# A two-layer cross network with an MLP on one core: who rounds which tile, and where a 39-matmul product is dealt

**Profile.** One profiled execution on the slowest core, in us unless ns is written; L12 is line 12 of the kernel. 1 busy time (PEld: TensorE's weight loads), 2 busy tenths in 40 slices (PEclk: granted clock), 3 DMA queues, 4 the chain that ended last, 5 costly groups with the idle time before them and its releaser, 6 DMA issues.

```text
span 235.8 us, 5020 instructions
## 1 busy us (share of the span) xinstructions
PE 208.8 (89%) x1857; PEld 166.4 (71%) x1857; DVE 156.0 (66%) x313; ACT 156.6 (66%) x302; POOL 122.9 (52%) x119
## 2 busy tenths in 40 slices
PE   4399799999789999996899999953989999999996
PEld 4388366676479976764786888843776788887995
DVE  3969899889757477998678664742586765562101
ACT  3895898779775477797769765843478775762201
POOL 4777777777777777778777777781000000000000
PEclk9859999999999999999999999995899999999999
DMA  4992029730000000000000000000000000000000
GB/s 130 219 276 55 8 63 289 197 95 7 8 7 8 8 8 8 7 6 4 8 11 6 7 10 6 8 4 3 0 3 0 6 0 0 3 0 0 3 3 0
DMA packets 8220, 8.75 MB, mean 37 GB/s; under 512 B 2951, under 2 KB 5804, under 8 KB 8196
## 3 DMA queue, kind: packets, MB, share of 16 engines
q1 hardware_dynamic: 4516, 7.48, 11.7%
q0 software_dynamic: 3680, 0.95, 3.9%
HBM read 8.42 MB, written 0.00 MB: 36 GB/s over the span
## 4 chain that ended last, share of the span: by engine, by line
POOL 50%; PE 27%; issue 18%; ACT 2%; DMA 1%; POOLq 1%; DVE 0%; ACTq 0%
POOL emb L415 50%; PE turn_bank L518 8%; PE x_bank L463 3%; PE g_bank L496 3%; PE pair_bank L440 2%; PE x_bank L465 2%; PE x_bank L466 2%; PE turn_bank L556 2%; PE turn_bank L529 2%; PE x_bank L478 1%; DMA ids_sb<-ids 1%; POOLq L88 1%; PE pair_bank L529 1%; ACT x1h L1020 1%; ACT prod_hi L1005 1%
## 5 line engine op out<-in xcount | busy, mean ns | idle before, releaser
L415 POOL DMA_INDIRECT emb<-tbl,ids_sb x115 | 122.7, 1067 | 37.2 <-issue 34.7
L1000 ACT ACTIVATE prod<-pair_bank 128x512 f32<-128x512 f32 (+1 forms) x112 | 66.0, 602 | 40.4 <-PE pair_bank L440 39.0
L840 DVE TENSOR_TENSOR prod_lo<-prod,prod_hi 128x512 fp32r<-128x512 f32 x96 | 63.9, 686 | 2.7
L463 PE MATMUL x_bank<-prod_hi,pair_w_hi 128*128 128x512 f32 (+1 forms) x112 | 63.6, 568 | 1.6 <-DVE prod_lo L840 1.4
L440 PE MATMUL pair_bank<-x,sel 117*128 117x512 bf16 (+1 forms) x112 | 42.8, 386 | 1.9 <-DVE x L815 1.6
L518 PE MATMUL turn_bank<-g_sb,w_sb 128*128 128x128 f32 x312 | 41.7, 277 | 0.0
L518 PEld LDWEIGHTS turn_bank<-g_sb,w_sb 128*128 128x128 f32 x312 | 39.4, 191 | 2.1
L1005 ACT ACTIVATE prod_hi<-prod 128x512 fp32r<-128x512 f32 x64 | 40.2, 628 | 0.1
L465 PE MATMUL x_bank<-prod_lo,pair_w_hi 128*128 128x512 f32 x96 | 38.0, 396 | 0.0
L466 PE MATMUL x_bank<-prod_hi,pair_w_lo 128*128 128x512 f32 x96 | 37.9, 395 | 0.0
L830 DVE CAST prod_hi<-prod 128x512 fp32r<-128x512 f32 x48 | 20.9, 436 | 23.6 <-ACT prod L1000 23.5
(11 more groups left out here) (143 smaller groups left out, 280.9 us busy)
## 6 DMA issues: line engine op xcount, KB each, us to landing
emb<-tbl,ids_sb POOLq DMA_INDIRECT x115, 2.4
tab<-small SPq DMA_DIRECT2D x2, 560.0 KB
wt<-w_top SPq DMA_DIRECT2D x2, 512.0 KB
tab<-small SPq DMA_DIRECT2D x1, 504.0 KB
wa<-pair_w_a SPq DMA_DIRECT2D x1, 448.0 KB, 7.1
wb<-pair_w_b SPq DMA_DIRECT2D x1, 448.0 KB, 7.6
wtd<-w_dense SPq DMA_DIRECT2D x1, 256.0 KB
dense_sb<-dense_t SPq DMA_DIRECT2D x1, 256.0 KB
```

Source lines behind the costliest of these rows:

```text
L415: pool.indirect_dma_start(out=emb[:, at:at + D], out_offset=None, in_=tables[f], in_offset=bass.IndirectOffsetOnAxis(ap=ids_sb[:, c * M + ...
L463: mm = pe.matmul(x1_banks[k % 2][:, :], pair_w_hi[p, t, :], hi(n), start=(t == 0), stop=(t == FULL))
L840: dve.tensor_tensor(lo(n), prod[rows, n % RING, :], prod_hi[rows, n % RING2, :], ALU.subtract).then_inc(lo_done, 1)
L1000: act.activation(prod[0:ROWS[t], n % RING, :], pair_bank[n % 2][0:ROWS[t], :], ACT.Square).then_inc(sq_done, 1)
```

**Starting point.**

| what | value |
|---|---|
| time, median of 3 runs | 239.24 us (239.17 to 239.38) |
| time of the profiled execution, and its span | 237.58 us, 235.8 us |
| PE (matmul) busy | 208.8 us, 89% |
| VectorE, ScalarE busy | 156.0 us, 156.6 us (66% each) |
| GpSimd busy | 122.9 us, 52%, nothing after slice 28 of 40 |
| GpSimd indirect DMAs (L415) | 115, mean 1067 ns, the last starts at 159.4 us |
| Square on ScalarE (L1000) | 112, mean 602 ns |
| rounding on ScalarE (L1005), 128 rows | 64, mean 628 ns |
| rounding on VectorE (L830) | 48, mean 436 ns |
| remainder on VectorE (L840), 128 rows | 96, mean 686 ns |
| layer 2 matmuls (L518), two records each | 312 records, mean 277 ns |
| the chain that ended last, by engine | GpSimd 50%, PE 27%, issue 18%, ScalarE 2% |
| granted TensorE clock, 155 to 163 and 163 to 171 us | 0.82, 0.76 |
| the same, 171 to 236 us | 1.00 |

**Task.**

```python
# e: (512, 39, 16), row ids[b, f] of each of 39 tables (1,000 to 125,000 rows of 16 floats)
e = jnp.stack([tbl_0[ids[:, 0]], ..., tbl_38[ids[:, 38]]], axis=1)
x0, xk, outs = e, e, []
for W in (W0, W1):                                # (39*39, 128) and (39*128, 128)
    Wr = W.reshape(39, xk.shape[1], 128)
    xk = jnp.einsum('bid,bjd,ijh->bhd', x0, xk, Wr)
    outs.append(xk)
z = jnp.sum(jnp.concatenate(outs, axis=1), axis=-1)      # (512, 256)
h = jnp.concatenate([z, dense_ctx], axis=1)
h = jnp.maximum(h @ W_top1 + b_top1, 0.0)                # 272 -> 512
h = jnp.maximum(h @ W_top2 + b_top2, 0.0)                # 512 -> 256
y = h @ W_top3                                           # 256 -> 1
```

**Change tried.** VectorE rounds tiles 1, 2, 4 and 5 of each block instead of 1, 3 and 5; ScalarE rounds 0, 3 and 6 instead of 0, 2, 4 and 6. In chunks 2 and 3 the 39 matmuls of layer 2 go three by three into tiles 14 to 26 of the chunk's 28 before; after, two or three each into tiles 12 to 27.

```diff
-DVE_ROUNDS = (1, 3, 5)
+DVE_ROUNDS = (1, 2, 4, 5)
...
+L2_FROM = NT + 5
...
-                if j == 2 and c >= 1 and c not in SEAMS:
-                    layer2(c - 1, 3 * t, 3 * t + 3)
-                if j == 3 and c >= 1 and t < 6 and c not in SEAMS:
-                    layer2(c - 1, 21 + 3 * t, 24 + 3 * t)
+                if j >= 1 and c >= 1 and c not in SEAMS and NT * j + t >= L2_FROM:
+                    at = NT * j + t - L2_FROM
+                    layer2(c - 1, M * at // (NT * NB - L2_FROM), M * (at + 1) // (NT * NB - L2_FROM))
```

**Predicted.** GpSimd's 115 gathers bound the kernel until 160.4 us, then chunk 3's own work, about 73 us. Terms of -1.2, +0.3 and +0.2 us sum to -0.7 us: 238.5 us, 237.4 to 240.1 us eight times in ten.

**After the run.** The kernel now needs 1.0% more time.

| | before | after |
|---|---|---|
| median of 41 runs each | 238.28 us (236.52 to 242.28) | 241.79 us (238.35 to 245.62) |
| the profiled execution, its span | 237.58 us, 235.8 us | 241.25 us, 239.4 us |
| last gather starts | 159.45 us | 164.25 us |
| from there to the end | 76.35 us | 75.15 us |
| mean of a gather | 1067 ns | 1109 ns |

The change made the kernel slower: ratio 1.0104, 95% interval 1.0078 to 1.0131. The forecast was faster, 238.5 us.

A forecast was written before the change was run, and what follows sets the result against it.

The forecast's parts named there:

- The bound: Up to chunk 3 GpSimd's 115 gathers, until 160.4 us, set the end; savings in chunks 0 to 2 only lengthen TensorE's wait.
- The gain in chunk 3: First two blocks of chunk 3: tile 2's rounding leaves ScalarE, x1h comes about 0.6 us earlier in each, -1.2 us.
- the waits that the forecast counted as 1.4 us in all: TensorE's three waits for x1h at the transpose, x1h standing directly behind a ScalarE rounding of 0.62 us.
- Layer 2's new places: Layer 2 begins at tile 12, behind ScalarE's last copies of g_sb and y; TensorE may wait once, +0.3 us.
- The gathers: Before 160 us: GpSimd's gathers stretch from one cast more per block and shifted subtractions, +0.2 us.
- Its case for a slower kernel: Added VectorE casts delay gathers, +1.8 us, with half the x1h gain: 240.7 us; slower by over 0.2% had chance 0.21.
- a cast was taken as harmless: GpSimd's gathers beside VectorE work: 0.94 us beside a cast, but 1.47 us beside two subtractions.
- An average rate of stretch per us of VectorE time: After 58 us: 12.8 us of gather stretch over 72 us of VectorE's busy time, 0.18 per us.

**Why the prediction was wrong.**

The main cause: the batch runs in four chunks, 0 to 3, and up to chunk 3 the kernel's time is the time of GpSimd's 115 gathers, which the new rounding on VectorE lengthens. In the traced executions the last gather ends at 158.4 to 160.4 us in the three kernels with the old rounding in chunks 0 to 2, and at 163.3 to 165.2 us in the three with the new one, 5.2 us later in the mean. Chunk 3 then gains about 1 us. The time rose from 238.28 to 241.79 us.

**The bound, right.** The forecast said that GpSimd sets the end up to chunk 3 and that savings of the other engines before it only lengthen TensorE's wait. The last gather moved by +4.80 us and the span by +3.60 us. With 47 of the 115 gathers replaced by plain transfers of other rows, so that GpSimd was done by 94 to 97 us, the same change made the kernel 3.9 us faster (240.2 to 236.34 us). In the traces 2.8 us of that come before chunk 3's fields: the savings in chunks 0 to 2 are real, and it is the gathers that keep them from counting.

**The gain in chunk 3, right in its mechanism, somewhat smaller.** It was put at -1.2 us: x1h, a block's layer 1 result that ScalarE copies for TensorE to transpose, was to come 0.6 us earlier in two blocks. In front of the first transpose of chunk 3 TensorE's wait fell from 0.68 to 0.16 us, and from the first such transpose to the second it took 10.17 us instead of 10.62: 0.97 us together. All traced kernels agree on this, those with the old rounding in chunk 3 (10.62 or 10.63 us) and those with the new (10.16 or 10.17 us). The third of the waits that the forecast counted as 1.4 us in all is in the last block, 0.47 us, and it stayed. In timed runs the gain alone can't be told from nothing: with the new rounding in chunk 3 only, the kernel took 236.34 us against 236.46 us.

**Layer 2's new places, a small loss, as said.** The wait for g_sb, layer 2's input, at tile 12 was put at +0.3 us. The weight load ahead of it waited 0.3 us, and from the second transpose to the end the traces have 52.9 us with the old dealing and 53.0 to 53.1 us with the new. The new dealing alone took 235.78 us against 236.46 us (ratio 0.9966 to 1.0098).

**The gathers, wrong: the step that failed.** The forecast granted +0.2 us for the longer gathers ("One cast more per block and shifted subtractions"); the last gather moved by +4.8 us. Its case for a slower kernel had this mechanism, at +1.8 us, still too small. Two errors are in it. First, a cast was taken as harmless from one gather of 0.94 us that began at 127.16 us, with a cast that began 0.01 us after it. What counts is which of the two was first. Of 131 gathers that began with VectorE idle and an operation starting beside them, 126 took no more than 0.97 us. A gather that begins inside a cast or a subtraction ends 0.82 us behind that operation's end, in the median (52 begun inside casts, 294 inside operations with two inputs). Second, a cast is followed at once by a subtraction. In all three kernels with the new rounding in chunks 0 to 2, and in none with the old, two gathers of chunk 0 that began some 0.1 us after a cast also waited for what VectorE had started behind it: 2.00 and about 2.33 us instead of 0.94. Stretch of gathers begun inside a cast went from 0.07 to 0.16 us to 3.19 to 3.26 us in all, 2.4 us of it in these two. The other gathers' stretch went from 12.6 to 14.6 us in the mean of three traces each; it includes single waits of 2.6 to 3.5 us with either rounding. Both together are 5.1 of the 5.2 us by which the last gather ends later. An average rate of stretch per us of VectorE time, on which the +1.8 us rested in part, can't hold this: it depends on where gather starts fall in VectorE's rhythm.

The Trainium skill, "SBUF — State Buffer", section "Who interferes with whom", describes the port pair that VectorE and GpSimd share as an exclusive lock, and says: "Issue order, not op shape, decides who blocks." The traces agree for both shapes here, casts and subtractions, by the 0.82 us above and by the 0.94 us of gathers that began first. Not every VectorE operation holds a gather up: of 52 that began with over 0.2 us left of a copy out of PSUM, or of the operation on one PSUM and one SBUF tile that makes `xblk`, none took over 0.97 us. That it is this lock, and not something else in which VectorE holds GpSimd up, no run here shows.

**What else it was not.** TensorE's clock was granted lower in the kernel after (0.943 against 0.971 in the mean), mostly from 58 to 90 us (0.79 there), and TensorE waits for gathers later anyway; with the gathers out of the way the changed kernel was the faster one although its mean was again the lower (0.964 against 0.971). The new rounding alone cost 3.4 us (interval of the ratio 1.0164 to 1.0296), and put into chunks 0 to 2 alone 4.15 us (1.0005 to 1.0206); so neither the new dealing nor the new rounding in chunk 3 is needed for the loss.

**What stays open.** How much of the loss is the added casts themselves and how much the shift of the subtractions was read from one trace of each kernel, and not measured by a run of its own. Two gathers alone can't be the whole: they make up 2.4 us. Nor is it shown why some gathers wait for a whole series of VectorE operations and others for one.

**What to carry to other kernels.**

Where GpSimd issues indirect DMAs on the path that sets the end, VectorE is not a free place for work, even if it has idle time: look at each gather's length and at what VectorE had under way when it began, and price the moved operation by the gathers that will begin inside it or inside the one right behind it. Here the same move would belong only in the part behind the last gather, where the traces have about 1 us for it and the timed runs can't show it. A single undisturbed overlap in a trace shows nothing unless it is seen which of the two began first.

**What the runs showed of the hardware that had not been expected.**

The clock at which chunk 3 begins differs from one execution to the next, and is worth more than the gain sought. With the new rounding in chunk 3 alone TensorE had stood 0.78 us, the granted clock stayed at 1.00 (2.4 GHz), and it took 7.29 us from the first transposes of chunk 3 (160.89 us) to the first transpose of x1h (168.18 us). With the new rounding in all chunks and the old dealing it had stood 4.0 us, the mean granted clock over 164 to 178 us was 0.63, so for much of it the lower level of 1.2 GHz, and the same stretch took 11.39 us (165.61 to 177.00 us). The two windows (us, busy times, then the clock):

```profile
160.00:170.00 10.00, 9.01 (x91) 6.96 (x91) 7.51 (x16) 7.64 (x17) 0.00 (x0) 1.00 0.00 0
```

```profile
164.00:178.00 14.00, 12.23 (x87) 9.73 (x88) 7.96 (x16) 6.92 (x15) 0.00 (x0) 0.63 0.01 1
```

In the kernel after TensorE had stood 4.0 us as well, but the clock was 0.77 in the mean over 167 to 176 us and the stretch took 8.77 us; so the length of the stand alone doesn't tell what follows. This, and where gathers happen to begin, may make the spread of the kernel before, which no run shows: 236.52 to 242.28 us over 41 runs, more than the effect that was forecast.
